# A StyleGAN-and-FFN kernel on eight cores: the weight preparation ahead of the first convolution is spread anew over the engines

## The chip, the cores and the metric

The program runs on all 8 cores of one Trainium2 chip, each core with 16 of the 128 samples and no traffic between cores. The metric is the device time of the slowest core in microseconds (us). TensorE is called PE here, VectorE DVE, ScalarE ACT, GpSimd POOL and SyncE SP; a matrix product of two float32 operands runs as two passes on PE, and each pass is one record in the trace.

## What is computed

```python
def layer(x, style, w, b, mw, mb, typ):        # x [B, 32, 512], 4 layers: same, up, same, down
    s = style @ mw.T + mb
    weight = SCALE * w * s[:, None, :, None]
    demod = rsqrt(sum(weight * weight, axis=(2, 3)) + EPS)
    weight = weight * demod[:, :, None, None]
    # convolution of width 3 with `weight`, bias, and a blur (1,3,3,1) on the up and down layers
x = x + ffn0(cond0(x, cond_512))   # gated FFN, 512 -> 2x1376 -> 512, SiLU
x = x + ffn1(cond1(x, cond_512))   # permute, 16 heads 32 -> 128 -> 32, GELU, permute back
```

`cond0` and `cond1` ("block" L = 0 and 1) are four linear layers each, with nothing non-linear between them.

## The kernel before

Because the four layers of a block are linear, the kernel multiplies them into one filter for each sample before it touches the data. The part ahead of the first convolution, "the front", does that:

- **Styles.** `style_products` (PE) gives the style factors of all 8 layers, `styles` (DVE) adds the bias into `sj`, squares it into `sq`, and squares and adds the weights into `wsq`. `first_sums` (PE) forms the demodulation sum of layer 2 of block 0 alone, `style_sums` those of all layers. `demodulation_sums` (DVE) adds EPS, `style_root` (ACT) takes the root, `demodulation` (DVE) the reciprocal and one Newton step; the result is `dj`. `tab` holds products of the factors (A1, A2, A3).
- **Steps.** The filter of a block is built from its last layer backwards, in six steps (`step`, `step_end` on PE, then `keep` on DVE, which multiplies the product in PSUM by factors). Steps are numbered 0 to 5 as (half of the samples `hh`, stage `st`): stage 0 takes `lift1` and the seeds (`first_matrix`), stage 1 takes `lift2a` and `lift2w`, stage 2 takes `lift3`. The result goes to `taps`, and `shift_taps` (SP) shifts it to the other partitions by 6 transfers for each half.
- **Second lifts.** `lift2a` and `lift2b` are layer 1's weights times fixed coefficients of the composed blurs. In the kernel before, `second_lifts` on POOL multiplies and adds them, 10 multiplies and adds a block. Behind them POOL has `first_matrix(G, pool, 1)`, the seeds of block 1.
- **Edges.** `net_products` (PE) and `net_values` (DVE) compute the sequence's ends exactly; they need group factors that `group_factors` (ACT) and `bias_factors` (POOL) prepare.

On PE the order is: `keep_warm` (products of a zero tile, kept only so that PE is busy), style products, `keep_warm`, sums, `keep_warm`, steps 0 to 5 of block 0, steps of block 1 with the edges between, convolution of block 0 (L841), FFN of block 0 (L914 to L916, `gate_up` from L1037), convolution of block 1, FFN of block 1. `WARM_UPS` counts the products of each `keep_warm`. The order on each engine is as written; waits are on semaphores.

Of the kernel before, what the change touches and what calls it, by code (L numbers as in the profile page):

```python
# [18 lines left out]
F32 = mybir.dt.float32  # L19
F32R = mybir.dt.float32r  # L20
I32 = mybir.dt.int32
ALU = mybir.AluOpType
# [4 lines left out]
P = 128  # L27
# [63 lines left out]
COEF, IDENT, PICK = 0, 2 * KT * TL, 2 * KT * TL + P  # L91
EYES = PICK + P
CONST_COLS = EYES + CH
W2R, W4, LIFT1, LIFT3A = 0, KT * CH, (KT + 1) * CH, (KT + 1 + TL) * CH
# [17 lines left out]
class Sems:  # L112


    def __init__(self, ctx, nc, L):
# [12 lines left out]
        self.seed = sem("seed")  # L128
        self.lifted = sem("lifted")
# [51 lines left out]
def build(nc, d, out):  # L181
# [4 lines left out]
    with ExitStack() as top:  # L186
# [15 lines left out]
        zeroed = top.enter_context(nc.semaphore("zeroed"))  # L202
        idle_ready = top.enter_context(nc.semaphore("idle_ready"))
        style_in = top.enter_context(nc.semaphore("style_in"))
        squares_in = top.enter_context(nc.semaphore("squares_in"))
# [27 lines left out]
        coef = const[:, COEF:IDENT].rearrange("p (w k a) -> p w k a", w=2, k=KT)  # L233
        ident = const[:, IDENT:PICK]
        pick_raw = const[:, PICK:EYES]
        ones = sb("ones", [P, P], F32R)
        last_parts = sb("last_parts", [2 * CH, BLOCKS, TB], F32R)
        eyes = const[0:2 * CH, EYES:CONST_COLS]
# [11 lines left out]
        sj, dj, va = (sb(n, [P, ALL, TB]) for n in ("sj", "dj", "va"))  # L250
        first_dj, first_va = (sb(n, [P, TB]) for n in ("first_dj", "first_va"))
# [15 lines left out]
        with ExitStack() as early:  # L267
# [6 lines left out]
            lift2_part = sb("lift2_part", [P, TL, CH], F32, early)  # L274
# [4 lines left out]
        w2r = [t[:, W2R:W4].rearrange("p (k o) -> p k o", k=KT) for t in lifts]  # L279
# [68 lines left out]
        def style_sums(pe, b):  # L348

            pe.wait_ge(zeroed, 3)  # L350
            pe.wait_ge(squared, 3)
# [20 lines left out]
        def styles(dve, link, products):  # L372
            dve.wait_ge(style_in, 16)
            link(V.tensor_scalar(modb, modb, SCALE, None, ALU.mult))
            dve.wait_ge(squares_in, 16)
            link(V.tensor_tensor(wio, wio, wio, ALU.mult))
            link(V.tensor_tensor(wio[:, :, 0, :], wio[:, :, 0, :], wio[:, :, 1, :], ALU.add))
            some, rest = (wio[:, :, k, :].unsqueeze(2).to_broadcast([P, BLOCKS, J, CH]) for k in (0, 2))
            V.tensor_tensor(wsq[:], some, rest, ALU.add).then_inc(squared, 1)
# [3 lines left out]
            dve.wait_ge(zeroed, 3)  # L383
# [6 lines left out]


        def style_root(act, first):
            act.wait_ge(summed, 1 if first else 2)
            src, dst = (first_va, first_dj) if first else (va, dj)
            nc.scalar.activation(dst[:], src[:], ACT.Sqrt).then_inc(roots, 1)

        def demodulation_sums(dve, b, first):
            dve.wait_ge(prods, 2 if first else 3)
            to, x = (first_va[:], b[:, 0:TB]) if first else (va[:], by_layer(b))
            V.tensor_scalar(to, x, EPS, None, ALU.add).then_inc(summed, 1)  # L400

        def demodulation(dve, link, block=None):

            first = block is None
            dve.wait_ge(roots, 1 if first else 2)
            own = None if first else slice(block * LAYERS, (block + 1) * LAYERS)
            v, y = (first_va[:], first_dj[:]) if first else (va[:, own, :], dj[:, own, :])
            link(V.reciprocal(y, y))
            link(V.scalar_tensor_tensor(v, v, -0.5, y, ALU.mult, ALU.mult))
            link(V.tensor_tensor(v, v, y, ALU.mult))  # L410
            last = V.scalar_tensor_tensor(y, v, 1.5, y, ALU.add, ALU.mult)
            if first:
                link(last)
            else:
                last.then_inc(demodulated, 1)

        def diagonal(pool, L):

            pool.wait_ge(const_in, 16)
# [9 lines left out]
            eye = eyes.unsqueeze(1).to_broadcast([2 * CH, TB, CH])  # L429
# [7 lines left out]
        def second_factor(dve, link):  # L437
            s_ = sj[:].rearrange("p (q l) n -> p q l n", q=BLOCKS)
            link(V.tensor_tensor(tab[:, :, A2, :], s_[:, :, 1, :], s_[:, :, 2, :], ALU.mult))

        def first_layers_factor(dve, block):
            dve.wait_ge(demodulated, block + 1)
            s_, d_ = (t[:].rearrange("p (q l) n -> p q l n", q=BLOCKS) for t in (sj, dj))
            if block == 1:
                V.tensor_tensor(tab[:, 1, A3, :], d_[:, 1, 2, :], s_[:, 1, 3, :], ALU.mult)
            V.tensor_tensor(tab[:, block, A1, :], d_[:, block, 0, :], d_[:, block, 1, :], ALU.mult
                            ).then_inc(layer_factors, 1)
            dve.wait_ge(layer_factors, block + 1)
# [8 lines left out]
        def group_factors(act):  # L457
# [4 lines left out]
            act.wait_ge(layer_factors, BLOCKS)  # L462
            act.wait_ge(tables, 1 + 2 * BLOCKS)
# [22 lines left out]
        def second_lifts(pool, L, link):  # L486

            pool.wait_ge(sems[L].lift_in, 16)
            pool.wait_ge(const_in, 16)
            for which, (lift, p0, m) in enumerate(((lift2a[L][:], 0, P), (lift2b[L], 3 * CH, CH))):  # L490
                if L == 1 and which == 1:

                    diagonal(pool, 0)

                reached = slice(0, TL - 1) if which == 0 else slice(2, TL)
                n = reached.stop - reached.start
                missing = lift[:, TL - 1:TL, :] if which == 0 else lift[:, 0:2, :]
                link(G.memset(missing, 0.0), wait=False)
                lift, part = lift[:, reached, :], lift2_part[p0:p0 + m, reached, :]
                for k in range(KT):  # L500
                    w = w2r[L][p0:p0 + m, k, :].unsqueeze(1).to_broadcast([m, n, CH])
                    f = coef[p0:p0 + m, which, k, reached].unsqueeze(2).to_broadcast([m, n, CH])
                    if k == 0:
                        link(G.tensor_tensor(lift, w, f, ALU.mult))
                    else:
                        link(G.tensor_tensor(part, w, f, ALU.mult))
                        link(G.tensor_tensor(lift, lift, part, ALU.add))

        N_LIFT2 = 2 * 2 * KT


# [5 lines left out]
        def first_matrix(eng, q, L):  # L517
# [3 lines left out]
            if L == 1:  # L521
                q.wait_ge(layer_factors, BLOCKS)
# [20 lines left out]
        def step(pe, L, n):  # L543
# [10 lines left out]
            if st == 1:  # L554
                pe.wait_ge(X.lift2, N_LIFT2)
                pe.wait_ge(lift2_padded, L + 1)
# [37 lines left out]
        def keep(dve, L, n):  # L594
# [5 lines left out]
            if st == 2:  # L600
                dve.wait_ge(X.scaled, 1)
                if L == 1:

                    dve.wait_ge(S.taps_in[hh], TAPS_IN)
                    if hh == 0:
                        dve.wait_ge(half_convolved, 1)
            full, own = slice(0, P), last_rows(L, n)
# [11 lines left out]
        def shift_taps(q, L, hh, shifts=SHIFTS):  # L619

            half = slice(hh * HN, (hh + 1) * HN)
            q.wait_ge(taps_zeroed, 3)
            q.wait_ge(sems[L].kept, len(STEPS) - 1 + hh)
# [200 lines left out]
        def convolve(pe, L, g, samples=range(GB)):  # L824
            X = sems[L]
            if samples[0] == 0:
                pe.wait_ge(X.taps_in[g // 2], TAPS_IN)
                if L == 0:
                    pe.wait_ge(S.x_in[0], 16)
                    pe.wait_ge(zeroed, 4)  # L830
# [93 lines left out]
        with nc.Block() as block:  # L924
            @block.sync
            def _(sp):
                sp.dma_start(style[:, 0:WIO], d["style"][:, 0:WIO]).then_inc(style_in, 16)
# [545 lines left out]
```

## Time and profile before

| | |
|---|---|
| median of 3 runs | 178.36 us (178.34 to 178.68) |
| the profiled execution | 178.47 us |
| its span (first to last instruction), slowest core | 176.5 us; all cores 174.5 to 176.5 |
| PE busy | 164.2 us, 93% of the span |
| DVE, ACT, POOL busy | 74.8, 51.5, 75.0 us |
| mean granted PE clock, core 5 | 1.000 |

The span is taken on the slowest core, number 5, and lies 1.97 us below the time of its execution. "Idle before" in a row is the time that the engine stood still ahead of the group, and the arrow says what ended it. The 256-column products are pipelined, so neighbouring records overlap.

### The profile page before, as it was taken

What the parts mean: (1) busy time and instruction counts of PE and PEld (TensorE: products, weight loads), DVE (VectorE), ACT (ScalarE), POOL (GpSimd) and SP (SyncE); (2) the same over time, 40 slices, a digit from 0 to 9 for tenths busy, and PEclk for the clock granted to TensorE, in tenths of its full rate; (3) what the DMA queues carried; (4) which work ended last, traced back from release to release, by engine and by line L of the source; (5) the groups of instructions that cost most, each with busy time, mean ns of one, the idle gap of its engine ahead of it and who ended that gap; (6) DMA issues with size and microseconds to landing.
All of it is one profiled execution on the core that took longest, in us unless ns stands there. A gap on an engine that the chain in (4) does not pass through costs nothing.

```text
span 176.5 us, 2424 instructions; the slowest of 8 cores (174.5 to 176.5 us)
## 1 busy us (share of the span) xinstructions
PE 164.2 (93%) x912; PEld 131.3 (74%) x912; DVE 74.8 (42%) x192; ACT 51.5 (29%) x91; POOL 75.0 (43%) x84
## 2 busy tenths in 40 slices
PE   7858889999999999999999999999999999999990
PEld 6737558889788888888888888887788899865320
DVE  7796889066504430404040312503444574441350
ACT  6341393006114414336131332011300001417640
POOL 8288880019925476373543628940000000170044
PEclk9999999999999999999999999999999999999999
DMA  5799738924799955514220000000033325653014
GB/s 147 202 238 305 241 107 223 257 100 137 183 283 290 273 185 175 170 20 166 59 78 0 0 0 0 4 0 0 0 119 118 104 81 125 173 131 107 4 59 178
DMA packets 15243, 22.24 MB, mean 126 GB/s; under 512 B 1824, under 2 KB 10656, under 8 KB 14976
## 3 DMA queue, kind: packets, MB, share of 16 engines
q1 hardware_dynamic: 12032, 13.51, 27.6%
q10 hardware_dynamic: 2560, 6.49, 12.1%
q0 software_dynamic: 640, 2.10, 3.7%
q8 instruction: 7, 0.11, 0.3%
q14 instruction: 4, 0.03, 0.1%
HBM read 15.01 MB, written 3.15 MB: 103 GB/s over the span
## 4 chain that ended last, share of the span: by engine, by line
PE 71%; DMA 10%; DVE 6%; ACT 5%; SPq 2%; issue 2%; POOL 1%; POOLq 1%; ACTq 0%
PE bank L915 16%; PE bank L916 16%; PE bank L914 16%; PE bank L841 7%; DMA x_rows<-res 5%; ACT hid L1239 3%; DMA const<-in_const 3%; PE bank L1163 3%; PE bank L1148 2%; PE bank L559 2%; DMA xin<-x_rows 2%; PE bank L560 2%; PE bank L655 2%; SPq L959 2%; DVE h L614 1%
## 5 line engine op out<-in xcount | busy, mean ns | idle before, releaser
L910 POOL TENSOR_TENSOR u_lo<-raw,u_hi 128x1024 fp32r<-128x1024 f32 (+1 forms) x11 | 26.5, 2411 | 43.3 <-ACT d_hi L904 30.4
L916 PE MATMUL bank<-z_hi,u_lo 128*128 128x512 f32 (+1 forms) x84 | 32.7, 390 | 0.0
L914 PE MATMUL bank<-z_hi,u_hi 128*128 128x512 f32 (+1 forms) x84 | 32.7, 389 | 0.0
L915 PE MATMUL bank<-z_lo,u_hi 128*128 128x512 f32 (+1 forms) x84 | 32.7, 389 | 0.0
L1295 DVE TENSOR_TENSOR hid<-hid,bank 128x512 f32<-128x512 f32 (+1 forms) x11 | 7.6, 688 | 57.2 <-PE bank L916 57.2
L841 PE MATMUL bank<-taps,xin 128*126 128x128 f32 (+1 forms) x192 | 23.7, 276 | 0.7 <-DMA xin<-x_rows 0.7
L841 PEld LDWEIGHTS bank<-taps,xin 128*126 128x126 f32 (+1 forms) x192 | 22.4, 190 | 1.9 <-issue 1.7
L1008 POOL DMA_INDIRECT picked<-x_columns,pcol_i x4 | 4.0, 1006 | 38.1 <-DMA x_columns<-columns 37.3
L915 PEld LDWEIGHTS bank<-z_lo,u_hi 128*128 128x128 f32 (+1 forms) x84 | 15.6, 185 | 3.6
L914 PEld LDWEIGHTS bank<-z_hi,u_hi 128*128 128x128 f32 (+1 forms) x84 | 15.6, 185 | 3.5
L916 PEld LDWEIGHTS bank<-z_hi,u_lo 128*128 128x128 f32 (+1 forms) x84 | 15.6, 185 | 3.5
L1223 ACT ACTIVATE hid<-bank 128x512 f32<-128x512 f32 (+1 forms) x11 | 6.6, 601 | 38.4 <-PE bank L916 33.6
L914 PE MATMUL bank<-d_hi,hid_hi 128*128 128x512 f32 (+1 forms) x44 | 17.2, 390 | 0.0
L915 PE MATMUL bank<-d_lo,hid_hi 128*128 128x512 f32 (+1 forms) x44 | 17.2, 390 | 0.0
L916 PE MATMUL bank<-d_hi,hid_lo 128*128 128x512 f32 (+1 forms) x44 | 17.1, 389 | 0.0
L904 ACT ACTIVATE u_hi<-raw 128x1024 fp32r<-128x1024 f32 (+1 forms) x11 | 11.4, 1038 | 17.4 <-PE bank L916 10.3
L910 POOL TENSOR_TENSOR d_lo<-raw,d_hi 128x512 fp32r<-128x512 f32 (+1 forms) x11 | 14.1, 1285 | 0.0
L815 ACT ACTIVATE rows<-bank 6x512 fp32r<-6x512 f32 x4 | 2.4, 588 | 35.9 <-issue 24.3
L1239 ACT ACTIVATE hid<-bank 128x512 f32<-128x512 f32 x16 | 8.3, 605 | 7.7 <-PE bank L1163 7.7
L914 PEld LDWEIGHTS bank<-d_hi,hid_hi 128*128 128x128 f32 (+1 forms) x44 | 8.3, 188 | 1.8
L916 PEld LDWEIGHTS bank<-d_hi,hid_lo 128*128 128x128 f32 (+1 forms) x44 | 8.3, 188 | 1.7
L915 PEld LDWEIGHTS bank<-d_lo,hid_hi 128*128 128x128 f32 (+1 forms) x44 | 8.3, 188 | 1.7
(156 smaller groups left out, 229.9 us busy)
## 6 DMA issues: line engine op xcount, KB each, us to landing
raw<-in_gu ACTq DMA_DIRECT2D x7, 512.0 KB, 3.8
raw<-in_dn ACTq DMA_DIRECT2D x7, 256.0 KB, 4.4
raw<-in_gu SPq DMA_DIRECT2D x3, 512.0 KB, 8.5
taps<-taps SPq DMA_DIRECT2D x8, 192.0 KB, 3.6
taps<-taps SPq DMA_DIRECT2D x4, 288.0 KB, 3.5
xin<-in_xc SPq DMA_DIRECT2D x1, 1024.0 KB, 8.4
res<-in_xr SPq DMA_DIRECT2D x1, 1024.0 KB, 5.5
x_rows<-res SPq DMA_DIRECT2D x4, 256.0 KB, 3.2
```

What stands on the lines that cost most here:

```text
L559: MM(a[:, at:at + HN], la[:, c0:c0 + P], h1a[:, half], start=True, stop=False)
L841: last = MM(dst[0:n], xin[:, b, 1 + s:1 + s + n], taps[:, J * (1 - s):J * (2 - s), CH * b:CH * (b + 1)], start=(bb == 0 and s == 1), stop= ...
L904: last = nc.scalar.activation(high, src, ACT.Copy)
L910: last = G.tensor_tensor(low, src, high.bitcast(F32), ALU.subtract)
L914: MM(dst, a_hi, b_hi, start=first, stop=False)
L915: MM(dst, a_hi, b_lo, start=False, stop=False)
L916: return MM(dst, a_lo, b_hi, start=False, stop=final)
L1008: G.indirect_dma_start(picked[:, q, :], None, x1_columns, bass.IndirectOffsetOnAxis(ap=pcol_i[:, q:q + 1], axis=0)).then_inc(N.picked, 16)
L1163: MM(head_banks[r][:, :], up[own, q, :], tp[own, q, :], start=True, stop=True).then_inc(N.first_ready, 1)
L1223: nc.scalar.activation(hid[0:m, c % 2, :], pair(c)[0][0:m, :], ACT.Silu).then_inc(S.act_done, 1)
L1239: nc.scalar.activation(hid1[:, h, :], head_banks[h % HPQ][:, :], ACT.Gelu).then_inc(N.act_done, 1)
L1295: V.tensor_tensor(hid[0:m, c % 2, :], hid[0:m, c % 2, :], pair(c)[1][0:m, :], ALU.mult).then_inc(S.mul_done, 1)
```

## The change

- The second lifts go from POOL to PE: POOL spreads an identity by the coefficients (`spread_tables`, three operations for both blocks), PE multiplies that by the weights of both blocks at once (`second_lifts`: 6 products, `last_second_lifts`: 5), ACT copies them out (`keep_lifts`, four operations).
- The style transfer is one instead of two. A new small transfer `first` (weights of layer 1, identity, coefficients) goes first on ACT's queue, then the first part of block 0's lifts, now 96 KB. The third lifts of block 0 move to SP's queue behind the arrival of `first`; the constants move behind `xin`.
- ACT squares the weights (`square_weights`); `first_sums` runs on three squared taps, so three products instead of one; POOL adds the squares for `style_sums`.
- ACT takes the roots from PSUM with EPS as bias, and copies the sums out with EPS; DVE's EPS additions go.
- For all layers but the first one needed, DVE keeps the reciprocal and POOL does the Newton step (four operations a block), the products A1 and A2 and A3 of block 1.
- The clearing of `h3`, `turned` and `zero_raw`, and ACT's copies into `rows` and `pick`, move; `WARM_UPS` goes from (6, 3, 5) to (7, 2, 1, 2).

```diff
         def first_sums(pe, b):
             own = slice(2 * CH, 3 * CH)
-            pe.wait_ge(squared, 2)
-            MM(b[:, 0:TB], wsq[own, 0, :, :].rearrange("p r o -> p (r o)"), sq[own, 0, 2, :], start=True, stop=True
-               ).then_inc(prods, 1)
+            pe.wait_ge(weights_squared, 1)
+            pe.wait_ge(squared, 1)
+            for k in range(KT):
+                last = MM(b[:, 0:TB], first_wsq[own, k].rearrange("p r o -> p (r o)"), sq[own, 0, 2, :],
+                          start=(k == 0), stop=(k == KT - 1))
+            last.then_inc(prods, 1)
+        def spread_tables(pool, part):
+            pool.wait_ge(first_in, 16)
+            eye = early_in[own_rows, EYES:COEF]
+            if part < 2:
+                own = slice(N_REACH // 2 * part, N_REACH // 2 * (part + 1))
+                shape = [KT * CH, N_REACH // 2, LAST_Q, CH]
+                ins = G.tensor_tensor(spread[own_rows, own], eye.unsqueeze(1).unsqueeze(1).to_broadcast(shape),
+                                      coef[:, own, :].unsqueeze(3).to_broadcast(shape), ALU.mult)
...
+        def second_lifts(pe):
+            pe.wait_ge(first_in, 16)
+            for a in range(N_REACH):
+                pe.wait_ge(spread_ready, 1 + a // (N_REACH // 2))
+                last = MM(lift_products[:, a].rearrange("p l o -> p (l o)"),
+                          spread[own_rows, a].rearrange("p q o -> p (q o)"), w2, start=True, stop=True)
+            last.then_inc(products_ready, 1)
...
+        def square_weights(act):
+            act.wait_ge(style_in, 16)
+            own = slice(2 * CH, 3 * CH)
+            nc.scalar.activation(first_wsq[own], wio[own, 0].unsqueeze(2).to_broadcast([CH, KT, J, CH]), ACT.Square
+                                 ).then_inc(weights_squared, 1)
+            act.wait_ge(weights_squared, 1)
+            nc.scalar.activation(wio, wio, ACT.Square).then_inc(weights_squared, 1)
+        def style_root(act, b, first):
+            act.wait_ge(eps_ready, 1)
+            act.wait_ge(prods, 2 if first else 3)
+            src, dst = (b[:, 0:TB], first_dj[:]) if first else (by_layer(b), dj[:])
+            nc.scalar.activation(dst, src, ACT.Sqrt, bias=eps[:, 0:1]).then_inc(roots, 1)
...
+        def demodulation(pool, block):
+            pool.wait_ge(inverse, block + 1)
+            pool.wait_ge(summed, 2)
+            v, y, t = (x[:, layers_of(block), :] for x in (va, dj, newton))
...
             @block.gpsimd
+                G.memset(seeds[0], 0.0).then_inc(below_seeds, 1)
                 G.memset(bd[:], 0.0).then_inc(bd_cleared, 1)
                 G.memset(nx, 0.0).then_inc(ends_cleared, 1)
-                G.memset(turned[:], 0.0).then_inc(turned_cleared, 1)
-                G.memset(seeds[0], 0.0).then_inc(below_seeds, 1)
+                spread_tables(pool, 0)
+                add_squares(pool)
+                spread_tables(pool, 1)
+                spread_tables(pool, 2)
+                second_factor(pool)
                 for L in range(BLOCKS):
                     G.memset(diag[L][:].bitcast(F32), 0.0).then_inc(below_diagonals, 1)
-                for L in range(BLOCKS):
-                    second_lifts(pool, L, Link(pool, sems[L].lift2))
+                G.memset(h3[:, 2, :], 0.0).then_inc(taps_cleared, 1)
+                demodulation(pool, 0)
+                first_layers_factor(pool, 0)
+                diagonal(pool, 0)
+                demodulation(pool, 1)
+                first_layers_factor(pool, 1)
                 first_matrix(G, pool, 1)
...
             @block.tensor
                 first_sums(pe, bank[6])
+                keep_warm(WARM_UPS[2])
                 style_sums(pe, bank[5])
-                keep_warm(WARM_UPS[2])
+                second_lifts(pe)
+                last_second_lifts(pe)
+                keep_warm(WARM_UPS[3])
...
-WARM_UPS = (6, 3, 5)
+WARM_UPS = (7, 2, 1, 2)
```

## Rows read from the trace of the kernel before

**Rows 1.** The page's first line, and core 6 in the list of cores
```profile
span 176.5 us, 2424 instructions; the slowest of 8 cores (174.5 to 176.5 us)
...
core 6: 175.9 us, clock 0.993
```

**Rows 2.** Timeline of PE, core 5: start us, us, what, idle before
```profile
1.04 2.93 PE L1021 MATMUL bank<-idle 128*128 128x128 f32 x12 [1.04 <-DVE idle L1246]
4.14 0.66 PE L344 MATMUL bank<-style 128*32 128x32 f32 x32 [0.17 <-DMA style<-in_style]
...
6.67 0.39 PE L361 MATMUL bank<-sq,wsq 32*128 32x16 f32 x2 [0.37 <-DVE sq L387]
...
7.84 1.33 PE L1021 MATMUL bank<-idle 128*128 128x128 f32 x10
9.91 0.70 PE L553 MATMUL bank<-h,lifts 128*128 128x256 f32 x2 [0.74 <-DVE h L525]
...
14.04 0.67 PE L559 MATMUL bank<-h,lift2a 128*128 128x256 f32 x2 [2.14 <-issue]
...
22.63 1.27 PE L553 MATMUL bank<-second_seed,lifts 96*128 96x256 f32 x4 [1.27 <-POOL second_seed L525]
...
31.61 2.92 PE L841 MATMUL bank<-taps,xin 128*128 128x128 f32 x24
```

**Rows 3.** Timeline of POOL, core 5
```profile
7.41 0.12 POOL L498 MEMSET lift2a<- 128x32 f32 x1 [3.30 <-DMA const<-in_const]
7.59 0.50 POOL L504 TENSOR_TENSOR lift2a<-lifts,const 128x192 f32<-128x192 f32 x1
...
14.00 0.13 POOL L498 MEMSET lift2a<- 128x32 f32 x1
...
17.86 1.04 POOL L431 TENSOR_TENSOR diag<-const,last_parts 64x512 fp32r<-64x512 f32 x1
...
21.97 1.19 POOL L525 TENSOR_TENSOR second_seed<-lifts,tab 96x256 f32<-96x256 f32 x2
```

**Rows 4.** Timeline of PE, core 6
```profile
21.34 1.27 PE L553 MATMUL bank<-second_seed,lifts 96*128 96x256 f32 x4 [0.89 <-POOL second_seed L525]
```

**Rows 5.** Timeline of DVE, core 5
```profile
5.12 0.36 DVE L376 TENSOR_TENSOR style<-style 128x192 f32<-128x192 f32 x1 [0.62 <-DMA style<-in_style]
...
6.12 0.28 DVE L382 SCALAR_TENSOR_TENSOR sj<-bank,style 128x128 f32<-128x128 f32 x1
6.44 0.79 DVE L387 TENSOR_TENSOR sq<-sj 32x32 f32<-32x32 f32 x4
...
11.24 1.76 DVE L614 TENSOR_TENSOR h<-bank,tab 128x256 f32<-128x256 f32 x4
```

**Rows 6.** Transfers issued 0.5 to 1.1 us, core 0: size, us to landing
```profile
lifts<-in_lifts ACTq DMA_DIRECT2D x1, 176.0 KB, 4.1
style<-in_style SPq DMA_DIRECT2D x1, 88.0 KB, 3.9
```

**Rows 7.** Timeline of ACT, core 5
```profile
11.58 2.15 ACT L688 ACTIVATE bd<-compact 32x384 f32<-32x384 f32 x4
```

**Rows 8.** Timeline of PE, core 0
```profile
9.55 2.45 PE L1021 MATMUL bank<-idle 128*128 128x128 f32 x10
11.79 1.06 PE L553 MATMUL bank<-h,lifts 128*128 128x256 f32 x2
...
15.04 0.59 PE L559 MATMUL bank<-h,lift2a 128*128 128x256 f32 x2
```

**Rows 9.** Windows of core 0: PE, PEld, DVE, ACT, POOL busy, PEclk, DMA share, GB/s
```profile
9.00:10.00 1.00, 1.00 (x6) 1.00 (x6) 0.89 (x3) 0.34 (x3) 0.80 (x3) 0.50 1.02 361
...
15.00:16.00 1.00, 1.00 (x6) 0.87 (x6) 0.75 (x2) 0.00 (x0) 0.84 (x3) 1.00 0.75 221
```

**Rows 10.** SP's issues of the shifts, core 5, and one issued about 27 us
```profile
23.26 8.60 SPq L629 DMA_DIRECT2D taps<-taps  x12
...
taps<-taps SPq DMA_DIRECT2D x1, 64.0 KB, 3.0
```

More of the change, by code:

```diff
@@ L278, in build @@
         hid_lo = sb("hid_lo", [P, HBUFS, TOK], F32R)
[L279 removed]
+        own_rows = slice(0, KT * CH)
+        w2 = early_in[own_rows, W2:EYES]
+        eyes = early_in[:, EYES:COEF]
+        coef = early_in[own_rows, COEF:LAST_COEF].rearrange("p (a q) -> p a q", a=N_REACH)
+        last_coef = early_in[own_rows, LAST_COEF:FIRST_COLS]
         w4 = [t[0:KT * CH, W4:LIFT1] for t in lifts]
@@ new lines, in second_lifts, with last_second_lifts @@
+        def second_lifts(pe):
[5 more added lines that the diff above has]
+            last.then_inc(products_ready, 1)
+        def last_second_lifts(pe):
+            pe.wait_ge(spread_ready, 3)
+            for a in range(N_LAST):
+                last = MM(last_products[KT * CH:P, a].rearrange("p l o -> p (l o)"), last_spread[own_rows, a], w2,
+                          start=True, stop=True)
+            last.then_inc(products_ready, 1)
@@ L364, in style_rows, with keep_lifts @@
+        def keep_lifts(act, L, which):
+            act.wait_ge(products_ready, which + 1)
+            act.wait_ge(lift2_padded, 2 * (L + 1))
+            dst, src = ((lift2a[L][:, slice(*REACH), :], lift_products[:, :, L, :]),
+                        (lift2b[L][:, slice(*LAST_REACH), :], last_products[KT * CH:P, :, L, :]))[which]
+            nc.scalar.activation(dst, src, ACT.Copy).then_inc(sems[L].lift2, 1)
+        N_LIFT2 = 2
         def style_rows(pe, L, b):
@@ new lines, in add_squares @@
+        def add_squares(pool):
+            pool.wait_ge(weights_squared, 2)
+            G.tensor_tensor(wide_sum[:], wio[:, :, 0, :], wio[:, :, 1, :], ALU.add).then_inc(squares_added, 1)
+            pool.wait_ge(squares_added, 1)
+            some, rest = (x.unsqueeze(2).to_broadcast([P, BLOCKS, J, CH]) for x in (wide_sum[:], wio[:, :, 2, :]))
+            G.tensor_tensor(wsq[:], some, rest, ALU.add).then_inc(squares_added, 1)
+        def style_root(act, b, first):
[3 more added lines that the diff above has]
+            nc.scalar.activation(dst, src, ACT.Sqrt, bias=eps[:, 0:1]).then_inc(roots, 1)
+            to = first_va[:] if first else va[:]
+            nc.scalar.activation(to, src, ACT.Copy, bias=EPS).then_inc(summed, 1)
@@ L484, in first_ends @@
                 G.tensor_tensor(end_places(nx, range(SUBS), seg, at), ends[:, n], by_style, ALU.mult).then_inc(done, 1)
[L486 to L509, printed above, removed]
         def factor(L, f, r, hh=None):
@@ L1192, in _ @@
             def _(act):
-                for part, there in (slice(0, LIFT3A), S.lift_in), (slice(LIFT3A, LIFT_COLS), third_in):
-                    act.dma_start(lifts[0][:, part], d["lifts"][0][:, part]).then_inc(there, 16)
+                act.dma_start(early_in[:], d["first"]).then_inc(first_in, 16)
+                act.dma_start(lifts[0][:, 0:LIFT3A], d["lifts"][0][:, 0:LIFT3A]).then_inc(S.lift_in, 16)
                 act.wait_ge(idle_ready, 1)
                 nc.scalar.activation(warm[:, 0:1], idle[0:PICK_ROWS, 0:1], ACT.Sqrt)
-                act.wait_ge(zeroed, 1)
+                square_weights(act)
+                style_root(act, bank[6], True)
+                style_tables(act)
+                style_root(act, bank[5], False)
+                for L in range(BLOCKS):
+                    for which in range(2):
+                        keep_lifts(act, L, which)
+                widen(act, 0)
+                group_factors(act)
+                act.wait_ge(zero_made, 1)
                 for g in range(SUBS):
@@ L1394, in shared_layouts @@
         lift3b[0, :, 4:] = 0
-        lifts[L, :, W2R:W4] = np.tile(weights[1].transpose(1, 2, 0), (J, 1, 1)).reshape(P, KT * CH)
+        first[0:KT * CH, W2 + L * CH:W2 + (L + 1) * CH] = weights[1].transpose(2, 1, 0).reshape(KT * CH, CH)
         lifts[L, 0:KT * CH, W4:LIFT1] = weights[3].transpose(2, 1, 0).reshape(KT * CH, CH)
```

179 lines of the change are left out of this document (102 added, 77 removed).

## The prediction

> **What bounds the kernel now.** I read the page's first lines and the list of cores, then each engine's timeline up to 42 us, the transfers, and last the same stretch on the other cores. PE is busy for 93% of the span, and from the first convolution on (31.61 us on core 5) it hardly stops [rows 2]; whatever reaches PE earlier there comes out at the end. So the question is when PE gets through the front. Two stops matter in it. PE stands for 2.14 us ahead of the first product with `lift2a` (L559, 14.04), and for 1.27 us ahead of block 1's first step (L553, 22.63) [rows 2]. Both end with POOL: it waits 3.30 us for the constants, starts the second lifts at 7.41, is through with block 0's at 14.00 and with block 1's just ahead of L525 at 21.97, whose first half releases PE [rows 3]. On core 6 it is the same wait, 0.89 us, released at 21.34 [rows 4]. So POOL's list of adds and multiplies sets the front on every core, and a core whose PE was slower in it still comes out at the same place.
>
> I use one marker: the start M of block 1's first step. Before, M is 22.63 on core 5, which ends at 176.5, and 21.34 on core 6, which ends at 175.9 [rows 1, 2, 4]. From M to the end are thus 153.9 and 154.6 us; I take these as unchanged.
>
> **The start.** The style transfer is one of 184 KB instead of 88 and 96. Its nearest row is the lift transfer of 176 KB, issued in the same moment and landing after 4.1 us on core 0 [rows 6]; on core 5 the 88 KB land for PE at 4.14 [rows 2]. I take 4.3 as arrival; bounds 3.9 (nothing added, less traffic beside it: 184 + 64 + 96 = 344 KB on the first queues instead of the 568 of both style parts and both lift parts) and 5.1, where DVE got the second part before [rows 5]. PE is not free sooner anyway: fourteen warm-up passes from 1.04 at the pace of twelve in 2.93 us end at 4.3 to 4.4 [rows 2].
>
> From 4.3: the style products 0.66 [rows 2], DVE's bias 0.28 and first square 0.2 with their gaps [rows 5] make 5.7. Before, this stood at 6.67 (L361), since DVE was busy with the weights' squares from 5.12 to 6.12 [rows 5]; they now run on ACT, 384 elements at 0.54 (2.15 over four, [rows 7]) and 192 at some 0.35, done by 5.3, under PE's own work. Four warm-up passes at 0.22 behind the products end at 5.85. So `first_sums` starts at 5.85 instead of 6.67.
>
> **PE up to the first step.** A pass of up to 128 columns takes about 0.12 us at 2.4 GHz (ten in 1.33, [rows 2]) and 0.22 to 0.24 at 1.2 GHz (ten in 2.45, [rows 8]). I take the same for 64 and 16 columns, since the weights loaded are still 128 columns; half of it is the lower bound. At 2.4 GHz:
> - `first_sums`, 3 products, 6 passes: 0.72 (before 2 passes)
> - warm-up, 2 passes: 0.23
> - `style_sums`, 4 passes: 0.47
> - second lifts, 12 passes: 1.44 (lower bound 0.7)
> - last second lifts, 10 passes of 32 weight columns: 0.8 (between 0.2, as the style products run, 32 in 0.66 [rows 2], and 1.2)
> - warm-up, 4 passes: 0.47
>
> The sum is 4.1, so the first step starts at 9.95. Before it was 9.91 [rows 2]. The seeds no longer set it: from L361 to L553 were 3.24 us; four passes more (0.48) and DVE's addition less (0.25) give 5.85 + 3.47 = 9.3. So PE's new work costs what the earlier start saves, and here nothing is won.
>
> What feeds PE there: POOL needs 0.50 for 192 elements and 1.04 for 512 [rows 3], so some 0.9 for each of the two spread tables of 384. The first follows the small transfer (about 4) and ends at 5; the squares' sums (0.3 and 0.65) end near 6.3, the second table near 7.2, the third near 7.7. PE wants them at 6.8, 8.0 and 8.7. Cover is 0.5 to 1.0 us; a POOL that is late by more shifts everything by the excess.
>
> **Steps 0 to 5 of block 0.** Between the first L553 and the first use of its result are two pairs of products (0.86 with their drain about 1.0) and `keep`, two of the four operations that take 1.76 [rows 5]: 1.95 us, so step 2 could start at 11.9. The lifts: products done at 9.5, four copies by ACT of 0.35 each, 10.3 for block 0. So L559 starts at 11.9 instead of 14.04. From there to M were 8.59 us, of which 1.27 idle: 7.32 [rows 2]. M = 19.2.
>
> Is that idle time really gone? POOL: reciprocals by DVE behind the seeds at 10.3; four dependent operations of 64 elements. There is no row of that size; above, 0.50 each (192 elements), below, 0.2, nothing of the work on PE's path either way. I take 0.33: 11.7; a factor 0.25; the diagonal 0.25 + 0.3 + 1.04 [rows 3], 13.7; block 1's Newton step 15.1, its factors 15.6, the first half of the seeds (1.19 over two, [rows 3]) 16.2. M at 19.2 leaves 3 us; at 0.50 each, 1.7. Layer factor 1 is there at 12.0, `keep` of step 2 wants it at 13.6. DVE loses two Newton steps of about 1.5 us each. POOL's `first_ends` and second diagonal end at 19.1, and PE asks for them at M + 1.9 and M + 2.6. ACT's copies into `rows` and `pick` now lie behind the group factors, about 20.6 to 23.1, and push the splitting of the weight pieces by 1 us; nobody asks for these before POOL, which is 15 us later.
>
> The Trainium skill speaks against one part of this: "GPSIMD Engine Reference", section "Engine selection", has elementwise work of two inputs about twice slower there than on VectorE. Rows 3 and 5 show less for 192 elements, 0.50 against 0.36. By the rule the eight operations would cost up to some 4 us instead of 2.6, which still lies inside those 3 us, so the sum would stay.
>
> **Behind the front.** The shifts: before, the first of them is issued at 23.26, and the sixth, 64 KB, about 27.0, landing at 30.0 [rows 10]; PE asks at 31.61. The last two `keep` operations follow PE's last product of block 0, so the first issue comes at M + 1.3, the sixth lands at M + 8.1, PE asks at M + 9.0. Cover 0.9. The weight pieces queue ahead on SP's queue until about 21.8, and the issue of the first shifts falls into their end; the sixth is issued at 24.2 and is clear of it. I cost it at nothing; if the cover is gone, up to 1 us.
>
> **The sum.** Core 5: 22.63 to 19.2, 3.4 us earlier, 173.1. Core 6: 21.34 to 19.2, 2.1 earlier, 173.8. The slowest core counts, and it changes: 176.5 to 173.8 is 2.7. The profiled execution took 178.47 for its span of 176.5 and stands 0.1 above the median of 178.36; 178.47 - 2.7 = 175.8. Bounds of the unknowns: the passes 1.3 faster (0.7 of the lifts, 0.6 of the last, then limited by the seeds at 9.3, so 0.65) and arrival 0.3 sooner give 174.8; arrival 0.8 later and 0.3 in POOL give 176.9. Its own range is 174.7 to 177.0.
>
> **Rivals.**
> 1. *The clock falls on a core.* Core 0 ran at a granted 0.50 at 9 to 10 us, after a stretch with little for PE, and at 1.00 again at 15 [rows 9]; from its L553 to its L559 were 3.25 instead of 1.95 [rows 8]. Before, POOL's chain hid that. Now nothing does. If it is low from 8 us on, the remaining 2.0 us ahead of the first step double and the steps cost 1.3 more: M = 22.5, and with core 0's rest (176.0 - 22.96) or core 5's 175.5 to 176.4, a time of 177.0 to 178.4; I put it at 177.5. For it: five warm-up products fewer in a row, many small passes. Against: PE has hardly a gap from 1.04 to 10 now. The Trainium skill, "TensorE: Matmul & The Clock Gate", section "What's actually happening", has the slow state as the one that activity releases; rows 9 agree in direction. Chance 0.22.
> 2. *Slower than before: the clock stays at 1.2 GHz from the start through the first steps.* The 4.1 us become 7.5, the first step starts at 13.3, the steps cost 1.3 more: L559 at 16.6, M = 23.9, core 5's end 177.8, a time of 179.7. It decides from M above 22.6, that is, with the clock low beyond about 13.5 us on a core. For it: core 0 stayed low for almost 7 us. Against: the first part of PE's queue is the same warm-up, longer. Chance 0.08.
> 3. *A transfer takes the gain.* The style lands at 5.1 or later on a core, or the shifts land late behind the pieces: 1 us, 176.8. Chance 0.10.
> 4. *The change does not do what it says on POOL:* tables late by over 1 us, PE idles within the second lifts: 177. Chance 0.04.
>
> **Chances.** The forecast has 0.56. Less than 0.2% (0.36 us) is about what a measurement of this kernel can't tell from no change. Slower by more: rival 2, 0.08. Within 0.2%: the upper end of rival 1, 0.06. Faster: the rest, 0.86. The range has to reach over rival 1's usual place, so 174.6 to 177.8.
>
> **What the profile would show.** `first_sums` at 5.8 to 6.0; PE without a stop from there to the first step at about 10, waiting neither for seeds nor for spread tables; L559's successor at 11.9; no idle ahead of block 1's first step, which starts near 19.2 on all cores; POOL's second seeds 2 to 3 us ahead of it; the convolution at M + 9.0 without a stop. A granted clock of 0.50 anywhere between 5 and 15 us makes the number wrong first; a wait on `taps` ahead of the convolution second.

## The result and the profile after

The changed kernel took 179.63 us (median of 20 runs, 178.33 to 180.91), the kernel before on the same chip 178.66 (20 runs). The ratio is 1.0051, 95% interval 1.0034 to 1.0068: half a per cent slower, where 175.8 us, some 1.5% faster, was forecast. The profiled execution took 180.45. Each kernel below was timed beside the kernel before on its own chip, whose median lay between 178.4 and 179.6, so the ratios are what to compare. A ratio leaves out the slow executions, those in which one die ran longer at a lower clock or that took over 1.5% more than the fastest of their kernel, and among these are the profiled ones of e6 and e13 and two of e11's six.

First the page's opening lines and two cores of the list, kernel after.

```profile
span 178.3 us, 2472 instructions; the slowest of 8 cores (174.4 to 178.3 us)
PE 170.2 (95%) x934; PEld 137.8 (77%) x934; DVE 69.0 (39%) x178; ACT 54.1 (30%) x99; POOL 71.0 (40%) x79
...
core 3: 178.3 us, clock 0.997
...
core 5: 175.4 us, clock 0.981
```

PE is busier (95% instead of 93%) and the slowest core is 1.8 us longer than in [rows 1]. PE's timeline on the slowest core, core 3, kernel after; it answers to [rows 2]:

```profile
1.04 3.35 PE L1111 MATMUL bank<-idle 128*128 128x128 f32 x14 [1.04 <-DVE idle L1342]
4.33 0.66 PE L368 MATMUL bank<-style 128*32 128x32 f32 x32
4.91 1.22 PE L1111 MATMUL bank<-idle 128*128 128x128 f32 x4
6.07 1.46 PE L388 MATMUL bank<-sq,first_wsq 32*128 32x16 f32 x6
...
8.79 2.77 PE L415 MATMUL bank<-early_in,spread 96*128 96x64 f32 x12
11.48 1.27 PE L423 MATMUL bank<-early_in,last_spread 96*32 96x64 f32 x10
12.69 1.23 PE L1111 MATMUL bank<-idle 128*128 128x128 f32 x4
13.71 1.06 PE L626 MATMUL bank<-h,lifts 128*128 128x256 f32 x2
...
16.95 0.59 PE L631 MATMUL bank<-h,lift2a 128*128 128x256 f32 x2
...
23.87 1.13 PE L626 MATMUL bank<-second_seed,lifts 96*128 96x256 f32 x4
27.08 0.70 PE L631 MATMUL bank<-h,lift2a 128*128 128x256 f32 x2 [0.42 <-DVE second_seed L692]
...
33.24 2.92 PE L920 MATMUL bank<-taps,xin 128*128 128x128 f32 x24
```

Behind the first row and up to block 1's first step no row has an idle time in brackets: both stops of [rows 2] are gone, as forecast. (Four other cores wait 0.17 to 0.62 us for `sq` ahead of the first sums, and nowhere else up to there.) But each pass is slow. Four warm-up passes took 1.22 us and twelve lift passes 2.77, 0.23 each, the pace of the ten in 2.45 of [rows 8] and not of the ten in 1.33 of [rows 2]. The first step starts at 13.71 where 9.95 was forecast, and M, the start of block 1's first step, is at 23.87 where 19.2 was.

The same on core 5, and its windows (PE, PEld, DVE, ACT, POOL busy, PEclk, DMA share, GB/s):

```profile
4.91 0.71 PE L1111 MATMUL bank<-idle 128*128 128x128 f32 x4
...
7.63 2.17 PE L415 MATMUL bank<-early_in,spread 96*128 96x64 f32 x12
9.73 1.27 PE L423 MATMUL bank<-early_in,last_spread 96*32 96x64 f32 x10
...
11.95 1.06 PE L626 MATMUL bank<-h,lifts 128*128 128x256 f32 x2
```
```profile
7.00:8.00 1.00, 0.86 (x9) 0.87 (x8) 0.84 (x5) 0.52 (x5) 1.00 (x4) 1.00 0.84 172
8.00:9.00 1.00, 1.00 (x9) 1.00 (x7) 0.96 (x4) 0.42 (x2) 0.40 (x1) 0.63 1.39 152
9.00:10.00 1.00, 1.00 (x7) 0.88 (x7) 0.43 (x1) 0.17 (x1) 0.41 (x2) 0.50 0.63 166
```

Here four warm-up passes take 0.71, so the clock has risen to 2.4 GHz; then, within the lifts, the granted clock falls to 0.50 and stays there up to 15 us. M is at 22.16. So there are two kinds of core. Six (0, 1 and 4 to 7) rise and fall again within the small products; their M is 21.16 to 22.62. Two (2 and 3) do not rise before 16 us; their M is 23.99 and 23.87, and they end last. On these two the PEclk column misleads: it prints 1.00 over the stretch (core 3, a window inside the lifts):

```profile
9.00:10.00 1.00, 1.00 (x6) 1.00 (x7) 0.96 (x4) 0.54 (x2) 0.00 (x0) 1.00 1.03 210
```

The six passes in that microsecond, though, are as many as the first of [rows 9] has at 0.50, and a lift pass takes 0.23. The same marks the slowest core in 16 of the 20 executions: a mean clock of 0.997 to 1.000 beside a span of 177.2 to 178.9 us. The reader should divide a row's time by its count before trusting the column.

The other engines of core 3, ACT, DVE and POOL, answering to [rows 5] and [rows 3].

```profile
3.54 0.52 ACT L462 ACTIVATE first_wsq<-style 32x384 f32<-32x384 f32 x1 [0.39 <-DMA style<-in_style]
```
```profile
9.05 0.76 DVE L598 TENSOR_TENSOR h<-lifts,tab 96x256 f32<-96x256 f32 x2
```
```profile
6.43 0.45 POOL L406 TENSOR_TENSOR last_spread<-early_in 96x160 f32<-96x160 f32 x1
...
10.73 0.32 POOL L508 TENSOR_TENSOR newton<-newton,va 128x64 f32<-128x64 f32 x1
...
18.68 0.29 POOL L506 TENSOR_TENSOR newton<-dj 128x64 f32<-128x64 f32 x1 [5.06 <-DVE dj L498]
...
20.55 1.18 POOL L598 TENSOR_TENSOR second_seed<-lifts,tab 96x256 f32<-96x256 f32 x2
```

The style is there at 3.54, the seeds at 9.8, the last spread table at 6.9 and the second seeds at 21.7, all ahead of PE. So PE's own pace sets M.

### The profile page after: what moved, and what is told of

Read it like the earlier page. It is cut to its first block, busy times and chain, and to the rows that moved or that the text cites. A ratio compares the mean times of both kernels' runs of the same rounds, so it can differ in the third digit from the quotient of the medians.

```text
span 178.3 us, 2472 instructions; the slowest of 8 cores (174.4 to 178.3 us)
## 1 busy us (share of the span) xinstructions
PE 170.2 (95%) x934; PEld 137.8 (77%) x934; DVE 69.0 (39%) x178; ACT 54.1 (30%) x99; POOL 71.0 (40%) x79
## 4 chain that ended last, share of the span: by engine, by line
PE 83%; ACT 4%; DMA 4%; DVE 3%; issue 1%; SPq 1%; POOLq 1%; POOL 1%; ACTq 0%; DVEq 0%
PE bank L994 15%; PE bank L993 15%; PE bank L995 15%; PE bank L920 11%; PE bank L1111 4%; ACT hid L1335 3%; PE bank L734 3%; PE bank L1256 3%; DMA xin<-x_rows 2%; PE bank L1241 2%; PE bank L631 2%; PE bank L632 2%; PE bank L415 1%; DMA x_rows<-res 1%; ACT z_hi L941 1%
```

## The experiments

The theory: TensorE's clock, low from the start on some cores and falling within the small products on others. The rivals: the lift products cost too much at either clock (their number), and something else in the change (the transfer, ACT's squares, the first sums) takes the gain.

**e1: the same products, wider.** Each second-lift product gets 125 moving columns instead of 64; the additional results are not used. The cut shows `second_lifts`; `last_second_lifts` is edited in the same way, and "..." stands for code left out.

```diff
-                last = MM(lift_products[:, a]..., spread..., w2, start=True, stop=True)
+                last = MM(bank[3][:, BLOCKS * CH * a:BLOCKS * CH * a + FIRST_COLS],
+                          spread..., early_in[own_rows, :], start=True, stop=True)
```

> The products of the second lifts take 125 columns of the first transfer as moving operand instead of 64; the surplus falls on places that the next product overwrites, so the lifts are the same and so is the number of passes. Theory A (PE's granted clock is low because the small products of the front give TensorE too little to stream): with more columns the clock stays at or comes back to 2.4 GHz earlier on several cores, the first step (L626) starts nearer to 10.5 to 11.5 than 13.7 on the slowest core, and the time falls by 1 to 2.5 us. Theory B (the number of passes ahead of the first step is the cost, at whatever clock): same first step or later, since the ten last passes grow from about 0.12 to up to 0.22 each: 0 to 1 us slower.

Measured: 1.0066 (1.0032 to 1.01); the gain of 1 to 2.5 us that the clock theory gave did not come. The list of cores, core 5's PE, and core 3's PE:

```profile
core 3: 177.8 us, clock 0.999
...
core 5: 173.1 us, clock 1.000
```
```profile
7.60 1.55 PE L415 MATMUL bank<-early_in,spread 96*128 96x125 f32 x12
9.09 1.25 PE L423 MATMUL bank<-early_in,last_spread 96*32 96x125 f32 x10
...
10.82 0.60 PE L626 MATMUL bank<-h,lifts 128*128 128x256 f32 x2
```
```profile
8.79 2.87 PE L415 MATMUL bank<-early_in,spread 96*128 96x125 f32 x12
11.59 2.29 PE L423 MATMUL bank<-early_in,last_spread 96*32 96x125 f32 x10
...
14.83 1.06 PE L626 MATMUL bank<-h,lifts 128*128 128x256 f32 x2
```

On four cores (1, 2, 5, 7) the clock rose and held: M 19.83 to 20.01, spans 173.1 to 174.7. Three (3, 4, 6) stayed low through the lifts: M 24.73, 177.8 to 178.7. Core 0 fell. One program, 5.6 us between its cores, and the slowest is the time. On four of the five cores where the clock rose it now held, against none of six in the change; three cores stayed low all the same, and on these the width costs another 1.1 us (first step 14.83 instead of 13.71).

**e2, e3: the lifts moved behind the first steps.** e2 moves the last lifts behind steps 0 and 1 and drops the last warm-up; e3 moves all lifts there and keeps the warm-up.

```diff
 second_lifts(pe)
-last_second_lifts(pe)
-keep_warm(WARM_UPS[3])
 for hh in range(2):
     step(pe, 0, hh)
     step_end(pe, 0, hh)
+last_second_lifts(pe)
```
```diff
-second_lifts(pe)
-last_second_lifts(pe)
 keep_warm(WARM_UPS[3])
 for hh in range(2):
     step(pe, 0, hh)
     step_end(pe, 0, hh)
+second_lifts(pe)
+last_second_lifts(pe)
```

> The ten passes of the last second lifts go behind steps 0 and 1, and the four warm-up passes ahead of step 0 are left out. Theory A and B both: the first step starts 2.2 us sooner at the low clock (11.5 instead of 13.7 on the slowest core), the step 2 then waits for the lifts, 1.3 + 0.6 us, so 0.3 to 1.5 us of the time comes back. Theory C (the loss is not in the front but in what follows the marker M): no change within 0.3 us.

> All 22 passes of the second lifts go behind steps 0 and 1; the warm-up passes stay. The first step is then free at 9.8 at the low clock (limit: the seeds at 9.5). Theory B: steps 0 and 1 move 3.9 us forward and the lifts lie behind them, 3.9 at the low clock plus 0.65 for ACT's copies, so step 2 starts 0.5 us later than now, less what `keep` had cost there: the same within 0.5 us. Theory A: the dense steps come first and bring the clock up sooner, so that the lifts run at 0.12 instead of 0.22 a pass: 1 to 2 us faster.

Measured: e2 1.01 (1.0046 to 1.0154), e3 0.9977 (0.995 to 1.0004). For e2 0.3 to 1.5 us less than the change was expected, and it took some 0.9 us more. Its M is 20.88 to 22.77 in the profiled execution, which at 178.36 is the fastest of eight with a median of 181.0; what its usual runs did isn't seen. e3 is 0.74%, 1.3 us, below the change, as the clock theory had it. In e3 three cores have M at 20.45 to 20.52; the latest core has 22.91.

**e4: no last warm-up.** `WARM_UPS = (7, 2, 1, 0)` instead of `(7, 2, 1, 2)`.

> The last four warm-up passes are left out (7, 2, 1, 0). Theory B: at the low clock they cost 1.0 us on PE's path; the time falls by 0.8 to 1.0 us. Theory A: the same 1.0 us, less what a clock that comes back later takes again; 0 to 1 us faster. Theory C: no change.

Measured: 0.9996 (0.9963 to 1.003). Two cores stayed low: first step 12.7, M 23.6. Leaving the four passes out saved 1.0 us up to the first step on these (13.71 in the change) and 0.3 to 0.4 up to M (23.87 and 23.99). The time fell by the 1.0 us expected, which takes the loss away and no more, and does not tell the theories apart.

**e5, e6: packed.** The first three lift products take the place of the warm-up ahead of the first sums, the rest follow the style sums, and no warm-up comes behind the style products. e6 adds the 125 columns for `second_lifts`.

```diff
 style_products(pe, bank[4])
-keep_warm(WARM_UPS[1])
+second_lifts(pe, 0)
 first_sums(pe, bank[6])
-keep_warm(WARM_UPS[2])
 style_sums(pe, bank[5])
-second_lifts(pe)
+second_lifts(pe, 1)
 last_second_lifts(pe)
-keep_warm(WARM_UPS[3])
```

> No warm-up pass is left behind the style products: the first three products of the second lifts stand in the place of the warm-up ahead of the first sums, the other three and the five last ones directly behind the style sums; ten to eleven fewer passes are ahead of step 0 than in the changed kernel, six of the rest lie where PE waited for the squares. Theory A (the clock): the passes left out were the only full ones, so more cores stay at or fall to 1.2 GHz; on these the first step starts at about 10.8 and M comes to 20.5 to 21.5, the time to 176 to 177.5. Theory B (the number of passes at any clock): the first step at 8.4 to 10.8, M at 18 to 20.5, the time 174 to 176. If the clock were the same as before the change, both would say 173.

> As the packed version, and the six first products of the second lifts take 125 columns as moving operand. Theory A: a core whose clock is at 2.4 GHz keeps it, as in the wide version, and the time falls below the packed one by 0.5 to 2 us. Theory B: the same as the packed version within 0.3 us, for a pass of 128 weight columns takes 0.12 or 0.22 us with 64 columns as with 125.

Measured: e5 0.9954 (0.993 to 0.9978), e6 0.9937 (0.9914 to 0.996). In e5 every core fell or stayed low; M 19.45 to 22.64. Fewer passes at the low clock give back what the clock takes. The columns of e6 were to bring 0.5 to 2 us over e5 and brought 0.3, within the intervals. In e6 two cores kept the clock, and here a second bound shows (core 1, PE):

```profile
18.33 1.13 PE L627 MATMUL bank<-second_seed,lifts 96*128 96x256 f32 x4
...
32.59 4.56 PE L921 MATMUL bank<-taps,xin 128*128 128x128 f32 x24 [4.82 <-DMA taps<-taps]
```

With M at 18.33 the shifts are issued from 19.61 on, while the last weight piece ahead of them lands only 13.3 us after its issue at 14.49, and the convolution waits 4.82 us. Core 6, with M at 18.41, has the same, 13.2 and 2.79; on the six cores with a later M no piece takes over 9.3 us and no shift is waited for. This is rival 3 of the prediction, which needs an M earlier than the change had in its profile. It is seen in this one execution alone, the longest of e6's eight (179.96; the others 177.15 to 178.02).

**e7: the kernel before, with nothing but the second lifts on PE.** Kernel before, `second_lifts` and `last_second_lifts` with their tables and copies and the transfer `first`, two warm-up products behind them; style in two transfers, weights squared by DVE, roots refined by DVE.

```diff
-                for L in range(BLOCKS):
-                    second_lifts(pool, L, Link(pool, sems[L].lift2))
+                for part in range(3):
+                    spread_tables(pool, part)
+                diagonal(pool, 0)
...
-                keep_warm(WARM_UPS[2])
+                second_lifts(pe)
+                last_second_lifts(pe)
+                keep_warm(2)
```

> The kernel before, and of the change only the second lifts by PE (spread tables by POOL, copies by ACT, four warm-up passes behind them instead of ten). Theory A and B: the first step comes as late as in the changed kernel or later, since the squares are still DVE's: 12 to 14 on the slowest core; M follows at the first step + 10.2, 22 to 24.5, the time 179 to 180.5: the lifts on PE alone make the loss. Theory C (another part of the change loses, the roots on POOL or the moved transfers): this kernel gains 1 us or more on the one before.

Measured: 1.0095 (1.0066 to 1.0124), more than the whole change costs. Core 0, PE:

```profile
8.89 2.77 PE L522 MATMUL bank<-early_in,spread 96*128 96x64 f32 x12
11.59 1.28 PE L530 MATMUL bank<-early_in,last_spread 96*32 96x64 f32 x10
...
13.81 1.06 PE L585 MATMUL bank<-h,lifts 128*128 128x256 f32 x2
```

The lifts alone, moved to PE, reproduce the loss, with the same 2.77 us; M is 23.15 to 24.41. The other edits thus give some 1.0095 - 1.0051 = 0.44% back, 0.8 us. So "something else in the change" is out.

**e8, e9, e10: the shifts out of the way.** SP issues the third weight piece behind the shifts; e8 is e5 with this, e9 is e6 with this. e10 is e5 itself, without this edit, with six first warm-up products instead of seven.

```diff
-                for c in range(RAWS):
+                for c in range(RAWS - 1):
                     load_piece(sp, c)
...
+                for c in range(RAWS - 1, RAWS):
+                    load_piece(sp, c)
```

> The packed version with the third weight piece (768 KB) issued behind the shifts instead of ahead of them. Theory D (a core whose clock holds reaches the convolution before the shifts have landed, because they queue behind the pieces; two such cores waited 4.8 and 2.8 us in the packed wide version): no core waits for shifts any more, and cores with M near 18.5 to 19.5 end at 171.7 to 173. The time goes by the slowest core, and that is one with the low clock: 0 to 0.7 us below the packed version. If the pieces do not matter: the same.

> The packed wide version with the third weight piece behind the shifts. Theory D: the waits of 2.8 and 4.8 us ahead of the convolution on cores with M near 18.4 are gone; 176 to 177.5, the slowest core being one whose first step starts at 11.5. Theory A: the fast cores of this version number at least two.

> The packed version with six warm-up products ahead of the style products instead of seven: the style transfer lands at 3.5, PE is free at 3.9 instead of 4.3. Theory B: everything moves 0.4 us forward, 0.4 us faster. Theory A: fewer cores get the clock up by then, and the slowest core, already at the low clock for all of the front, moves by 0.4 too; 0 to 0.4 us faster.

Measured: e8 0.9942 (0.9914 to 0.9969), e9 0.9931 (0.9901 to 0.996), e10 0.996 (0.9935 to 0.9986). In the profiles of e8 and e9 no core waits for `taps`, though the ratios hardly move, and e9's 178.49 missed the 176 to 177.5 expected (the kernel before took 179.56 on that chip). In e9 three cores with the clock up have M at 18.22 to 18.45, the convolution 9.37 later, and spans of 171.4 to 171.7. Four cores with M at 21.26 to 21.57 end at 174.8 to 176.3 and set the time. One warm-up product less, e10 against e5, changes nothing clear of noise (0.996 and 0.9954; latest M 22.21 and 22.64): the 0.4 us that PE starts sooner does not show.

**e11, e12: a longer warm-up at the start.** e9 with nine and with twelve first warm-up products instead of seven: `WARM_UPS = (9, 2, 1, 2)` and `(12, 2, 1, 2)`.

> The packed wide version with the late piece, and nine instead of seven warm-up products ahead of the style products, four passes or 0.9 us more at the low clock. Theory A (what decides on a core is whether its clock has risen when the small products begin): fewer cores run the front at 1.2 GHz; a core with the clock up starts its first step at 10.1 and has M at 19.3, where one without had 11.5 and 21.6; the time falls by up to 1.5 us if no core is left low, and does not move if one is. Theory B: 0.9 us slower.

> The same with twelve warm-up products first, ten passes or 2.2 us more at the low clock, 1.2 at the high one. Theory A: hardly a core is left low; the first step at 10.5 to 11.5 on all cores, M at 19.5 to 20.5, the cores' spans close together at 173 to 174.5 and the time 175 to 176. Theory B: 2.2 us slower than with seven, 180.

Measured: e11 0.9827 (0.9783 to 0.987), e12 0.9869 (0.984 to 0.9897), medians 176.46 and 176.24 beside 178.66. These beat both kernels, by more than 1%, and with them the passes as such are out as the cause: the ten that e12 adds to e9 cost up to 5.49 - 3.36 = 2.1 us at the start, and the time is still lower. Core 5 of e12, PE:

```profile
1.04 5.49 PE L1114 MATMUL bank<-idle 128*128 128x128 f32 x24 [1.04 <-DVE idle L1343]
6.85 0.93 PE L415 MATMUL bank<-early_in,spread 96*128 96x125 f32 x6
8.97 0.88 PE L415 MATMUL bank<-early_in,spread 96*128 96x125 f32 x6
...
10.56 0.70 PE L627 MATMUL bank<-h,lifts 128*128 128x256 f32 x2
...
19.68 1.13 PE L627 MATMUL bank<-second_seed,lifts 96*128 96x256 f32 x4
```

The style is there at 3.71 on this core, PE turns to it only at 6.46, and yet M is 19.68. All eight cores are up at their first lifts and hold: M 18.62 to 19.81, spans 172.1 to 174.9. With nine, six cores have M at 18.47 to 19.23, and two fell (21.43, 21.36). e11's gain is the less steady: two cores have a mean clock of 0.972 to 0.980 in each of three executions (176.88 to 177.4), none is under 0.99 in the other three (174.71 to 176.05), so by the medians e11 and e12 are alike.

**e13, e14, e15: warm-up and width apart.** All with twelve first warm-up products: e13 is the changed kernel and nothing else, e14 is e1 with them, e15 is e12 with 64 columns.

> The changed kernel with twelve instead of seven warm-up products first, nothing else. If it is enough that the clock has risen before the small products begin, no core starts its first step at 13.7 any more, and the time falls by 1 us or more in spite of the 1.2 to 2.2 us that the warm-up takes. If the clock also has to be held through the small products (64 columns), most cores fall back to 1.2 GHz within the second lifts, the first step starts at 12 to 13.5, and the time is the changed kernel's within 0.7 us or above.

> The changed kernel with twelve warm-up products first and 125 moving columns in the second lifts. Theory A: the clock is up on nearly every core and stays up; the first step starts at 11.5 to 12 on all of them, M at 20.5 to 21, the slowest span 175 and the time 176.5 to 177: this is the forecast's own order of work at the forecast's clock. Theory B: 2 us above the wide version, 182.

> The packed version with the late piece, 64 columns and twelve warm-up products first. If holding the clock needs the wide products: 0.5 to 1.5 us above the same kernel with 125 columns (176.24). If a short stretch of small products does not let it fall: the same.

Measured: e13 0.9994 (0.9953 to 1.0036), e14 0.9933 (0.9911 to 0.9955), e15 0.9933 (0.9903 to 0.9963). e15 is 1.1 us above e12, as expected if the wide products hold the clock, and e14's 177.34 is 0.3 above what was expected. e13 came out between its two branches: seven cores are up and hold (M 19.76 to 20.78, spans 172.9 to 174.4). Core 2 fell, M 23.93, and its 177.7 is the time; its PE and windows:

```profile
9.38 1.72 PE L415 MATMUL bank<-early_in,spread 96*128 96x64 f32 x12
11.03 1.27 PE L423 MATMUL bank<-early_in,last_spread 96*32 96x64 f32 x10
...
13.25 1.06 PE L626 MATMUL bank<-h,lifts 128*128 128x256 f32 x2
```
```profile
9.00:10.00 1.00, 1.00 (x12) 1.00 (x11) 0.76 (x4) 0.89 (x7) 0.50 (x2) 1.00 1.35 220
10.00:11.00 1.00, 1.00 (x8) 0.91 (x7) 0.93 (x5) 0.17 (x2) 0.00 (x0) 0.76 0.85 210
11.00:12.00 1.00, 1.00 (x11) 0.97 (x10) 0.48 (x2) 0.33 (x1) 0.36 (x2) 0.50 0.80 262
```

PE is busy without a gap while the clock falls within the 64-column products. In e14, the same order with 125 columns, none of eight fell (M 20.52 to 21.61). In e15 four of eight fell (0, 1, 3, 5: M 20.86 to 22.02), in its twin e12 with 125 columns none. Both parts counted: with twelve products ahead every core reached the lifts at 2.4 GHz, and where the products behind were the wide ones none of sixteen cores fell, where they were the narrow ones five of sixteen.

The other executions say the same without a profile, by span and mean clock of each core. e13's twelve fall into two groups: in three no core's mean clock is under 0.99, and they took 176.65, 177.07 and 177.26; in nine one to three cores have 0.971 to 0.981, and they took 179.05 to 180.07. In e14's ten and e12's six no core is under 0.99 and none is longer than 175.9 us. So e13's ratio of 0.9994 is a mixture: with all eight cores up the changed kernel gains 1.2 to 1.8 us on the 178.42 of the kernel before, in spite of the longer warm-up.

## Why the prediction was wrong

**The step that failed** is "PE up to the first step": its sum "at 2.4 GHz" of 4.1 us. Core 3 took 13.71 - 6.07 = 7.64 us. Where the clock held, the sum itself was right: in e13, the same program behind a longer warm-up, core 5 has its first sums at 6.64 and its first step at 10.75, 4.11 us. The working had the other value in hand, 7.5 us at 1.2 GHz in rival 2 (first step 13.3, L559 16.6, M 23.9, 179.7), and gave it 0.08; core 3 came out at 13.71, 16.95 and 23.87, with 180.45 profiled and 179.63 as median. That M agrees so closely is luck: the steps started 0.35 later and took 6.92 instead of 7.32. Rival 1 (M 22.5) is what five of the other six did, 22.16 to 22.62. The forecast M of 19.2 held on none of the eight.

The error lay in three readings. "PE has hardly a gap from 1.04 to 10 now" was taken as a reason for a high clock; core 3 had no gap and did not rise, and core 2 of e13 had none from 8 us on and fell behind 10. And [rows 8] and [rows 9] were read as one core's mishap. With eight cores the slowest counts, so what one in eight does is the usual case for the time; before, POOL's chain covered it, and the change took that cover away.

The third is what the working leaves out: cores 1 and 4 of the kernel before did what rival 2 describes. PE, core 4:

```profile
4.71 1.65 PE L1021 MATMUL bank<-idle 128*128 128x128 f32 x6
...
9.38 2.45 PE L1021 MATMUL bank<-idle 128*128 128x128 f32 x10
11.62 1.06 PE L553 MATMUL bank<-h,lifts 128*128 128x256 f32 x2
```

A warm-up pass takes 0.25 to 0.28 us on it up to the first step, PEclk prints 1.00 over that stretch, and its M of 22.54 came only after 0.80 us of waiting for POOL. On core 1 the ten take 2.45 too, and M is at 21.70 after a wait of 0.79. With cores 0 and 7, whose granted clock fell to 0.50, four of eight cores were low on their way to the first step before the change.

**What held.** No wait stands directly ahead of M on any core, the seeds are ready at 9.8 (forecast 9.3), the style arrives at 3.54 (4.3, though PE's fourteen passes end at 4.39 anyway), POOL's dependent operations take 0.24 to 0.32 each (0.33), a warm-up pass at 2.4 GHz as costed. On core 3 POOL was done with the second seeds 2.1 us before M, within the forecast's 2 to 3, but not by its sum: they were to be half done at 16.2 and started at 20.55, since POOL stood 5.06 us for DVE's reciprocals (L498), which come late where PE is late. The rule of the Trainium skill, "GPSIMD Engine Reference", section "Engine selection", that elementwise work of two inputs is about twice slower on GpSimd, had nothing to decide: POOL waited. The rule in "TensorE: Matmul & The Clock Gate", section "What's actually happening", that activity brings TensorE up from its lower clock, agrees in direction with e9, e11 and e12, where 14, 18 and 24 first passes left 3, 6 and 8 of eight cores up through the lifts; core 3 of the change and core 2 of e13 show that a PE busy without a gap was not enough, and there the measurement decides. The rest from M to the end was 153.2 to 155.1 us (153.9 and 154.6 used).

**Smaller misses.** Behind M is a wait of 0.42 us on DVE for block 1's second step: M to the convolution is 9.37 instead of 9.0 (8.97 to 9.29 before). Rival 3's late shifts did not occur in the change, and did on both cores of e6 whose M came under 18.5.

**What the mechanism is worth.** Cores with the clock up come near the forecast's gain: core 5 of e1 has a span of 173.1 us, the figure that the sum had for core 5, in part by luck, for M is 19.83 and not 19.2 and the rest 153.3 and not 153.9. For the program as a whole the three executions of e13 with every core up are the fair comparison, 176.65 to 177.26.

**Left open.** What decides which core rises when: in e12 the same 24 first passes took 4.43 us on core 1 and 5.49 on core 5.

**The next bound.** e12's slowest cores, 5 and 6, lose 1.0 and 1.2 us more than core 1 between the convolution's start and the gate products. Their traces show it; core 5, ACT and PE:

```profile
37.51 1.06 ACT L984 ACTIVATE u_hi<-raw 128x1024 fp32r<-128x1024 f32 x1 [9.28 <-DMA raw<-in_dn]
...
39.11 1.20 ACT L895 ACTIVATE rows<-bank 6x512 fp32r<-6x512 f32 x2
```
```profile
40.46 0.94 PE L930 MATMUL bank<-rows,pick 128*128 128x512 f32 x3 [0.79 <-ACT rows L895]
```

ACT waits for the weight piece that now goes behind the shifts (issued at 30.47, landed 7.0 us later), splits it, and only then copies `rows`, for which PE waits 0.79 us, on core 6 1.01; on core 1 ACT has the piece at 34.91 and PE does not wait. So moving the piece has a price of its own here.

## What to carry to other kernels

Where a chain of another engine covers TensorE's warm-up, price the products that take its place at 1.2 GHz on at least one core, and let that core make the sum: of eight, the slowest is the time. Read the pace of the rows on every core of the profile before, not on the slowest alone. An engine without a gap is no evidence of a high clock: try a longer warm-up ahead and wider products together, since neither alone was enough here. Where the times of a kernel fall into two groups, a mean of them hides what is gained. Then look for the next bound at once: here it was a queue of weight pieces ahead of the shifts, and after that the piece moved behind them.

## What the runs showed of the hardware

- With the clock up, twelve lift passes cost 1.50 us with 64 columns and 1.55 with 125; at 1.2 GHz 2.77 and 2.87. The ten passes with 32 weight columns cost 0.75 (64 columns) and 1.25 (125) up, 1.27 and 2.29 low: there the width is paid.
- A clock that had risen fell back within products that followed each other without a gap (e13, core 2: 1.00, 0.76, 0.50 in successive microseconds, PE busy 1.00 in each).
- On cores 2 and 3 of the changed kernel the granted clock reads 1.00 over stretches whose passes take 0.23 us, and on core 5 over its first fourteen passes, 3.36 us or 0.24 each.
- The one style transfer of 184 KB landed 2.8 us after its issue on core 0, sooner than the 88 KB in 3.9 of [rows 6]; less is on the first queues beside it.
